# Second attention of a two-layer block: four heads side by side, softmax sums by GpSimd, the values' operand by ScalarE

## The chip, the cores and the metric

One core of a Trainium2 chip runs the whole kernel. The metric is the device time of one execution in microseconds (us); the span in the profile is the time from the first to the last instruction of the program.

## The reference, cut to what matters

The kernel computes two layers on x of 4 sequences x 1024 tokens x 128 features: attention, feed-forward, time mix, feed-forward, a second attention, experts, a single-head attention, experts. The change concerns the second attention alone:

```python
q_blhd = jnp.einsum('bld,dhk->blhk', x_bld, Wq)
latent_bll = jnp.einsum('bld,dc->blc', x_bld, Wkv_down)      # 32 per token
k_blhd = jnp.einsum('blc,chk->blhk', latent_bll, Wk_up)
v_blhd = jnp.einsum('blc,chk->blhk', latent_bll, Wv_up)
attn = jnp.einsum('bqhd,bkhd->bhqk', q_blhd, k_blhd) / jnp.sqrt(HD)   # 16 heads, HD = 64
attn = jax.nn.softmax(jnp.where(causal_mask, attn, neg_inf), axis=-1)
y_blhd = jnp.einsum('bhqk,bkhd->bqhd', attn, v_blhd)
return jnp.einsum('bqhd,hdo->bqo', y_blhd, Wout)
```

The kernel folds the up-projections into the query and output weights, so that all 16 heads share one key row set and one value per token, both of d = 32 features (the latent).

## The kernel before

The function `attention` runs twice, once in each layer, with other numbers in `cf`: the first attention has G=4 heads in a group, M=32 rows of the output bank per head and d=8 value features; the second has G=2, M=64, d=32. A step treats one group of G heads of one sequence. The second attention has 8 groups for each of 4 sequences, 32 steps; the first 4 for each, 16 steps. The loop over sequences (`over_batches`) is a hardware loop of three turns with the groups written out, and a fourth sequence written out behind it.

In a step, kb counts the 8 blocks of 128 keys. For each kb, head and half of 512 queries TensorE makes scores in one of three banks (L833, L835, with the mask on diagonal blocks at L838); ScalarE takes the exponential into `probs` (L928), which has two slots, kb even and odd. Blocks above the diagonal are left out, so kb has 1024 - 128 kb queries. Once the scores of kb are issued, TensorE multiplies the probabilities of kb-1 with the values (`values`, L855): the heads of a group stand beside each other in columns of the array and rows of `outp`, M each. The values' operand `vop` holds d columns of values, set by VectorE (L980), and, set once by GpSimd, a column of ones behind them, whose product is the sum of the softmax.

Between these, TensorE issues units that find the maxima of later groups (L806): eight narrow ones per two heads for the group after next, sixteen wide ones for the next. VectorE reduces each from PSUM (L947), or with the mask `maskw` added if it holds a diagonal block (L950). `turn_max` (L815) and a short chain on VectorE (L962 to L968) make two rows of shifts from them, which SyncE (SP) stores and loads again as rows of the query operand (L752, L754). At the end of a step VectorE copies `outp` to SBUF (L1001) and SP stores it, a transfer per head and one for the sums (L761, L763).

All order between engines is by semaphores; each engine runs its own instructions in the order written. GpSimd only fills constants here. Before the second attention it works in the projection `project`: VectorE subtracts a rounded piece from a product (L1301, inputs in PSUM and SBUF, for the latent both in SBUF), ScalarE rounds again, GpSimd subtracts that (L1317).

Of the kernel before, what the change touches and what calls it, by code (L numbers as in the profile page):

```python
# [14 lines left out]
ALU = mybir.AluOpType  # L15
# [591 lines left out]
class Cfg:  # L607
# [3 lines left out]
    def __init__(self, G, M, HR, SR, d, scale, k_per_head):  # L611
        self.G, self.M, self.HR, self.SR, self.d, self.scale, self.k_per_head = G, M, HR, SR, d, scale, k_per_head
        self.GN = 16 // G
        self.KG = G if k_per_head else 1
        self.rows = [(96 + 3 * HR if SR else 96), (98 + 3 * HR if SR else 98)]
        self.base = [96, 98] if SR else [0, 0]

def attention(nc, k, tag, cf, qp, kp, qs, ks, vsrc, o_scr, l_scr, m_scr):
# [9 lines left out]
    U = 12 * G  # L629
    MU = 12 * G + MB  # L630
# [4 lines left out]
    NARROW_U, WIDE_U = 4 * G, 8 * G  # L635
    NPC = 8 * 4

# [6 lines left out]
    with ExitStack() as st:  # L644
# [4 lines left out]
        K1 = c.sb("K1", [P, 2, KG, T], BF16)  # L649
        probs = c.sb("probs", [P, 2, G, T])  # L650
        vop = c.sb("vop", [P, 2, QT, VG, M])
        mpart = c.sb("mpart", [P, 2, G, QT])
        mrow = c.sb("mrow", [G * QT, 2, P], BF16)
        first = c.sb("first", [G * QT, P])
        osb = c.sb("osb", [P, 2, T])
        masked = c.sb("masked", [P, MB, CH], BF16)
        score = c.ps("score", [P, SB, CH])
# [12 lines left out]
        s_ms, s_passed = c.sem("shift_stored"), c.sem("sync_passed")  # L670
        s_dpassed, s_filled = c.sem("vector_passed"), c.sem("unused_maxima_filled")
        block = st.enter_context(nc.Block())

# [30 lines left out]
        def ahead(b, g, m):  # L704

            if isinstance(b, int) and b == NB - 1 and g + m >= GN:
                return None
            for _ in range(m):
                b, g = nxt(b, g)
            return b, g  # L710

        def over_batches(eng, step):
# [12 lines left out]
        def _(sp):  # L725
# [58 lines left out]
            for i in range(2):  # L784

                sp.wait_ge(s_os[i], 16 * (G + 1) * (NB * GN // 2 + 1))

        @block.gpsimd
        def _(pool):
            pool.memset(K1[SHIFT_ROW:SHIFT_ROW + 2, :, :, :], 1.0).then_inc(s_set, 1)  # L790
            pool.wait_ge(s_set, 1)
            pool.memset(vop[:], 0.0).then_inc(s_set, 1)
            pool.wait_ge(s_set, 2)
            pool.memset(vop[:, :, :, :, d:d + 1], 1.0).then_inc(s_set, 1)

        @block.tensor
        def _(pe):
            def max_unit(b, g, unit, u):
# [6 lines left out]
                pe.wait_ge(s_mxf, n * MU + u + 1)  # L805
# [3 lines left out]
            def turn_max(b, g):  # L809
                n = b * GN + g  # L810
                u = NARROW_U + WIDE_U

                pe.wait_ge(s_mxf, n * MU + u + MB)
# [27 lines left out]
            def values(b, g, kb):  # L841

                n = b * GN + g

                pe.wait_ge(s_exp, n * U + half_units(kb + 1) + SB)
                if kb == 0:
                    pe.wait_ge(s_vop, n + 1)

                    pe.wait_ge(s_oev, n + 1)
                for half in range(2):  # L850
                    lo, hi = max(half * CH, kb * P), (half + 1) * CH
                    if lo >= hi:
                        continue
                    for j in range(G):
                        last = pe.matmul(outp[M * j:M * (j + 1), half, lo - half * CH:CH],  # L855
                                         vop[:, g % 2, kb, j % VG, :], probs[:, kb % 2, j, lo:hi],
                                         start=(kb == 0), stop=(kb == (3 if half == 0 else 7)))
                last.then_inc(s_pv, 1)

            def all_max_units(b, g, units, u):  # L860
                for i, unit in enumerate(units):
                    max_unit(b, g, unit, u + i)

            pe.wait_ge(s_filled, 1)
            await_rows0(0, 0)
            all_max_units(0, 0, NARROW, 0)
            all_max_units(0, 0, WIDE, NARROW_U)
            turn_max(0, 0)
            await_rows0(0, 1)
            all_max_units(0, 1, NARROW, 0)  # L870

            def step(b, g):
# [9 lines left out]
                def next_wide():  # L882
                    i, unit = next(wide)
                    if one:
                        max_unit(*one, unit, NARROW_U + i)

# [22 lines left out]
                for _ in range(G - 1):  # L909
                    next_narrow()  # L910

            over_batches(pe, step)

        @block.scalar
        def _(act):
            act.sem_inc(s_exp, SB)

            def step(b, g):
                n = b * GN + g
                for kb in range(QT):  # L920

                    act.wait_ge(s_pv, n * 8 + kb - 1 + NPC)
                    for j in range(G):
                        for half in halves(kb):
# [3 lines left out]
                            act.activation(probs[:, kb % 2, j, lo:hi], score[:, h % SB, lo - half * CH:CH], ACT.Exp,  # L928
                                           scale=cf.scale).then_inc(s_exp, 1)

            over_batches(act, step)

        @block.vector
        def _(dve):
            dve.memset(mpart[:, 1, :, 0:4], NEG).then_inc(s_filled, 1)
            dve.sem_inc(s_mxf, MB)
            dve.sem_inc(s_oev, 1)
            dve.sem_inc(s_os[0], 16 * (G + 1))
            dve.sem_inc(s_os[1], 16 * (G + 1))

            def reduce_units(b, g, units, u):
                n = b * GN + g
                for qt, part, j in units:
                    w = min((qt + 1) * P, (part + 1) * CH) - part * CH
                    dve.wait_ge(s_mx, n * MU + u + 1)
                    if part * CH + w < (qt + 1) * P:
# [7 lines left out]

            def finish_max(b, g):
                n = b * GN + g
                u = NARROW_U + WIDE_U
# [3 lines left out]
                dve.wait_ge(s_mx, n * MU + u + MB)  # L961
                dve.tensor_copy(first[:], parts[0]).then_inc(s_mc, 1)  # L962
# [9 lines left out]

            def wide_maxima(b, g):
                reduce_units(b, g, WIDE, NARROW_U)
                finish_max(b, g)

# [5 lines left out]
            dve.wait_ge(s_set, 3)  # L982
            values(0, 0)
            reduce_units(0, 0, NARROW, 0)
            wide_maxima(0, 0)
            reduce_units(0, 1, NARROW, 0)

            def step(b, g):
                n = b * GN + g
                one, two = ahead(b, g, 1), ahead(b, g, 2)  # L990
                if one:
                    values(*one)

# [4 lines left out]

                dve.wait_ge(s_pv, n * 8 + 8 + NPC)
                dve.wait_ge(s_os[g % 2], 16 * (G + 1) * (b * (GN // 2) + g // 2 + 1))  # L1000
# [353 lines left out]
def layer1_attention(nc, k, ins, scr, xs):  # L1354
# [3 lines left out]
    with ExitStack() as outer:  # L1358
        co = Ctx(nc, outer, "a1")
        lt = co.sb("lt", [P, NT, LD])  # L1360
        with ExitStack() as wst:
# [44 lines left out]
            def load(c, sem):  # L1406
# [1513 lines left out]
```

## Time and profile before

| | |
|---|---|
| device time, median of 3 runs | 3052.63 us (3051.08 to 3052.76) |
| profiled execution | 3054.7 us, span 3052.9 us |
| busy in the span: PE / DVE / ACT / POOL | 75% / 56% / 43% / 16% |
| mean granted TensorE clock | 0.861 |

Both attentions use the same lines and tile names (`at_...`); the first runs until about 810 us, the second from 1383 to 2158 us. A row of the timeline gives start, duration, engine, line, operation, tiles, shape and count of merged instructions, and in brackets the idle time before it and what ended that.

### The profile page before, as it was taken

The page shows a single profiled execution, that of the slowest core. Times are in us where ns is not written, and L with a number is a line of the kernel's source. Part 1 is how long each engine was busy: PE and PEld are TensorE (multiplying, and loading weights), DVE is VectorE, ACT ScalarE, POOL GpSimd, SP SyncE. Part 2 cuts the span into 40 slices and gives each one's busy share as a digit, 9 for nine tenths or more (in the row PEclk, how much of TensorE's full clock was granted, in tenths as well). Part 3 has the DMA queues.
Part 4 walks back from the last instruction along what each step waited for, and adds up shares of the span by engine and source line. Part 5 has one row for each costly group of instructions (what it writes and reads, how often), then busy time and mean ns, then how long its engine had stood idle before and what let it go on. Part 6 is the DMA issues. An engine that isn't in the chain of part 4 may idle for free. (4 is left out here: it accounts for less than half of the span.)

```text
span 3052.9 us, 47721 instructions
## 1 busy us (share of the span) xinstructions
PE 2288.3 (75%) x13512; PEld 1237.1 (41%) x13512; DVE 1721.6 (56%) x5414; ACT 1303.1 (43%) x2495; POOL 487.9 (16%) x524
## 2 busy tenths in 40 slices
PE   3549999999685048777999999999676381977282
PEld 1214444444353026522444444444454270654262
DVE  3647676777235976275666656665366124666323
ACT  2406565666355545363444444544132141342140
POOL 1400000000003000051000000000044471043554
PEclk9859999999787559887999999999788595988596
DMA  4272545452120002153122221221300242000154
GB/s 131 78 142 54 99 84 102 83 102 41 39 72 3 1 8 78 22 152 85 44 60 54 52 55 44 61 55 33 122 17 29 67 142 71 1 4 20 47 142 124
DMA packets 177914, 199.90 MB, mean 65 GB/s; under 512 B 36384, under 2 KB 117920, under 8 KB 177568
## 3 DMA queue, kind: packets, MB, share of 16 engines
q1 hardware_dynamic: 160000, 173.72, 22.8%
q0 software_dynamic: 9216, 19.02, 1.9%
q10 hardware_dynamic: 8448, 4.20, 0.5%
q8 instruction: 111, 1.82, 0.3%
q14 instruction: 139, 1.14, 0.1%
HBM read 127.09 MB, written 69.76 MB: 64 GB/s over the span
## 5 line engine op out<-in xcount | busy, mean ns | idle before, releaser
L928 ACT ACTIVATE at_probs<-at_score 128x512 f32<-128x512 f32 (+3 forms) x1536 | 718.3, 491 | 693.6 <-PE at_score L838 591.7
L806 PE MATMUL at_mx<-at_K,at_Q 96*128 96x512 bf16 (+7 forms) x1536 | 515.3, 341 | 78.0 <-DMA at_K<-k 38.8
L950 DVE CUSTOM_DVE_ANT_0 at_masked<-at_mx,g_maskw 128x512 bf16<-128x512 f32 (+3 forms) x1024 | 477.4, 488 | 158.9 <-PE at_mx L806 154.2
L833 PE MATMUL at_score<-at_Q,at_K 96*128 96x512 bf16 (+7 forms) x1536 | 506.2, 330 | 32.3 <-DMA at_Q<-m 16.8
L835 PE MATMUL at_score<-at_Q,at_K 98*128 98x512 bf16 (+7 forms) x1536 | 502.6, 330 | 0.0
L947 DVE TENSOR_REDUCE at_mpart<-at_mx 128x1 f32<-128x512 f32 x512 | 352.2, 688 | 168.8 <-PE at_mx L806 167.8
L855 PE MATMUL at_outp<-at_probs,at_vop 128*32 128x512 f32 (+6 forms) x3072 | 444.3, 497 | 0.0
L806 PEld LDWEIGHTS at_mx<-at_K,at_Q 120*128 120x128 bf16 (+1 forms) x1536 | 149.5, 99 | 284.2 <-issue 64.9
L833 PEld LDWEIGHTS at_score<-at_Q,at_K 120*128 120x128 bf16 (+1 forms) x1536 | 150.4, 98 | 277.4 <-issue 121.3
L1033 POOL MEMSET n_spread<- 16x128 f32 (+1 forms) x2 | 0.7, 354 | 1429.1 <-POOLq L644 1429.1
L838 PE MATMUL at_score<-g_maskkq,g_identb 128*128 128x128 bf16 x1024 | 225.2, 220 | 0.0
L835 PEld LDWEIGHTS at_score<-at_Q,at_K 122*128 122x128 bf16 (+1 forms) x1536 | 149.3, 97 | 96.5 <-issue 5.0
L855 PEld LDWEIGHTS at_outp<-at_probs,at_vop 128*32 128x32 f32 (+1 forms) x3072 | 124.2, 122 | 137.3 <-ACT at_probs L928 71.6
L1317 POOL TENSOR_TENSOR p_pieces<-p_rest,p_pieces 128x512 bf16<-128x512 f32 (+1 forms) x72 | 85.2, 1209 | 464.1 <-ACT p_pieces L1262 464.1
L838 PEld LDWEIGHTS at_score<-g_maskkq,g_identb 128*128 128x128 bf16 x1024 | 101.4, 99 | 52.6 <-issue 3.6
L1001 DVE COPY at_osb<-at_outp 128x1024 f32<-128x1024 f32 x48 | 58.7, 1224 | 56.8 <-PE at_outp L855 55.8
L950 DVE DVE_READ_ACCUMULATOR2_ANT at_mpart<- 128x1 f32 x1024 | 85.2, 83 | 0.6
L2605 POOL DMA_INDIRECT back<-m0e_ye,m0e_target x80 | 76.6, 958 | 55.2 <-DVE m0e_ye L2596 32.0
L2605 POOL DMA_INDIRECT back<-m1e_ye,m1e_target x80 | 76.6, 958 | 54.5 <-DVE m1e_ye L2596 31.4
L1636 PE MATMUL wkv_out<-wkv_wo,wkv_y 128*128 128x128 f32 x64 | 15.0, 429 | 90.8 <-DVE b_zt L1615 54.2
L962 DVE COPY at_first<-at_mx 16x128 f32<-16x128 f32 (+1 forms) x48 | 13.4, 279 | 120.3 <-PE at_mx L815 120.3
L1936 POOL DMA_INDIRECT buf<-m1x_z,m1x_slot x64 | 66.5, 1039 | 77.4 <-DVE m1x_slot L2075 59.1
(467 smaller groups left out, 3463.6 us busy)
## 6 DMA issues: line engine op xcount, KB each, us to landing
at_Q<-q SPq DMA_DIRECT2D x192, 128.0 KB, 3.0
at_Q<-qr SPq DMA_DIRECT2D x72, 256.0 KB, 6.7
at_K<-kr SPq DMA_DIRECT2D x72, 256.0 KB, 7.8
q<-p_pieces SPq DMA_DIRECT2D x40, 384.0 KB, 3.3
at_K<-k SPq DMA_DIRECT2D x168, 64.0 KB, 2.3
buf<-g_zeros SPq DMA_DIRECT2D x32, 325.0 KB, 5.2
o<-at_osb SPq DMA_DIRECT2D x64, 128.0 KB
n_oc<-o SPq DMA_DIRECT2D x8, 1024.0 KB, 4.9
```

What stands on the lines that cost most here:

```text
L806: pe.matmul(mx[:, u % MB, 0:hi - lo], Q0[0:R, g % 4, j, qt * P:(qt + 1) * P], K0[0:R, g % 4, j % KG, lo:hi], start=True, stop=True).then_i ...
L833: pe.matmul(bank, K0[0:R0, g % 4, j % KG, kb * P:(kb + 1) * P], Q0[0:R0, g % 4, j, lo:hi], start=True, stop=False)
L835: last = pe.matmul(bank, K1[0:R1, g % 2, j % KG, kb * P:(kb + 1) * P], Q1[0:R1, g % 2, j, lo:hi], start=False, stop=not diag)
L838: last = pe.matmul(bank[:, 0:P], k.identb[:], k.maskkq[:], start=False, stop=True)
L855: last = pe.matmul(outp[M * j:M * (j + 1), half, lo - half * CH:CH], vop[:, g % 2, kb, j % VG, :], probs[:, kb % 2, j, lo:hi], start=(kb = ...
L928: act.activation(probs[:, kb % 2, j, lo:hi], score[:, h % SB, lo - half * CH:CH], ACT.Exp, scale=cf.scale).then_inc(s_exp, 1)
L947: dve.reduce_max(mpart[:, part, j, qt:qt + 1], mx[:, u % MB, 0:w], AX).then_inc(s_mxf, 1)
L950: dve.tensor_tensor_reduce(masked[:, u % MB, 0:w], mx[:, u % MB, 0:w], k.maskw[:, CH - w:CH], 1.0, NEG, ALU.add, ALU.max, mpart[:, part, j ...
L1001: dve.tensor_copy(osb[:, g % 2, :], outp[:].rearrange("p h t -> p (h t)")).then_inc(s_oev, 1)
L1317: pool.tensor_tensor(pcs[n][:, g, LO, :], rest[0:it.rows, n, :], pcs[n][:, g, MID, :], ALU.subtract).then_inc(s_lo, 1)
L1936: pool.indirect_dma_start(buf, bass.IndirectOffsetOnAxis(ap=slot[:, n, t:t + 1], axis=0), z[:, t, :], None).then_inc(s_out, 16)
L2605: pool.indirect_dma_start(back, bass.IndirectOffsetOnAxis(ap=target[:, e, t:t + 1], axis=0), ye[:, e % YR, t, :], None).then_inc(s_o[e % Y ...
```

## The change

The second attention runs with G=4 and M=32, so that a step has four heads, and there are 16 steps. With d = M the column of ones has no place. A switch `SUMS` (true where d == M, so not in the first attention) turns on another way to the sums:

- GpSimd adds the probabilities of kb = 1 to 6 into `acc`, block after block and head after head (`add_probs`); `probs` gets a third slot, and exponentials wait for the add that frees their slot.
- At the end of a step TensorE multiplies `acc`, and kb = 7 straight from `probs`, with a block of ones (`sums`), into two of the three banks of the maxima; VectorE copies them to `lsb`, and SP stores every 32nd row.
- `vop` is set by ScalarE at kb = 5 of the step before, by VectorE no more.
- The maxima's units are renumbered to make place for the sums between narrow and wide ones.

```diff
+        self.pool_sums = d == M
...
+    SUMS = cf.pool_sums
+    SU = MB if SUMS else 0
+    MU = 12 * G + SU + MB
+    NBP = 3 if SUMS else 2
+    ADDED = 6
...
-        probs = c.sb("probs", [P, 2, G, T])
+        probs = c.sb("probs", [P, NBP, G, T])
...
+        def earlier_sums(b, g):
+
+            if ahead(b, g, 1):
+                return (b * GN + g + 1) * MU + NARROW_U + SU
+            return NB * GN * MU + SU
+
+        def added(n, kb, j):
+            return (n + 1) * AU + 1 + (kb - 1) * G + j + 1
...
+                if SUMS:
+                    sp.dma_start(o_scr[ds(g * G * d, G * d), ds(first_token(b), T)], osb[:, g % 2, :]).then_inc(s_os[g % 2], 16)
+                    base, u = sum_units(b, g)
+
+                    wait(s_mxf, base + u + 2 * MB)
+                    sp.dma_start(l_scr[ds(g * G, G), ds(first_token(b), T)],
+                                 lsb[0:(G - 1) * M + 1:M, g % 2, :]).then_inc(s_os[g % 2], 16)
+                    return
...
+        def add_probs(b, g):
+
+            pool = nc.gpsimd
+            n = b * GN + g
+            for kb in range(1, ADDED + 1):
+                for j in range(G):
+                    pool.wait_ge(s_exp, n * U + half_units(kb) + len(halves(kb)) * (j + 1) + SB)
+                    if kb == 1 and j == 0:
+
+                        pool.wait_ge(s_mx, earlier_sums(b, g))
+                        pool.tensor_tensor(acc[:, :, 0:P], probs[:, 0, :, 0:P],
+                                           k.zeros[:, 0:G * P].rearrange("p (j t) -> p j t", t=P), ALU.add).then_inc(s_acc, 1)
+                    if kb > 1:
+                        pool.wait_ge(s_acc, added(n, kb - 1, j))
+                    so_far = probs[:, 0, j, P:T] if kb == 1 else acc[:, j, kb * P:T]
+                    pool.tensor_tensor(acc[:, j, kb * P:T], so_far, probs[:, kb % NBP, j, kb * P:T],
+                                       ALU.add).then_inc(s_acc, 1)
...
+            def sums(b, g):
+
+                base, u = sum_units(b, g)
+
+                pe.wait_ge(s_acc, added(b * GN + g, ADDED, G - 1))
+                for half in range(2):
+                    bank = mx[:, (u + half) % MB, :]
+
+                    pe.wait_ge(s_mxf, base + u + half + 1)
+                    for j in range(G):
+                        last = pe.matmul(bank[M * j:M * (j + 1), :], ones[:], acc[:, j, half * CH:(half + 1) * CH],
+                                         start=True, stop=(half == 0))
+                    if half == 1:
+                        for j in range(G):
+                            last = pe.matmul(bank[M * j:M * (j + 1), CH - P:CH], ones[:],
+                                             probs[:, (QT - 1) % NBP, j, T - P:T], start=False, stop=True)
+                    last.then_inc(s_mx, 1 + half * (SU - 2))
...
                 for _ in range(G - 1):
                     next_narrow()
+                if SUMS:
+                    sums(b, g)
...
+            def set_values(b, g):
+                act.sem_inc(s_apassed, 1)
+                act.activation(vop[:, g % 2, :, :, 0:d], vsrc(b, g), ACT.Copy).then_inc(s_vop, 1)
...
-                    act.wait_ge(s_pv, n * 8 + kb - 1 + NPC)
+                    act.wait_ge(s_pv, n * 8 + (kb - 1 if kb < 2 or not SUMS else max(kb - 2, 0)) + NPC)
+                    if SUMS and kb == 1:
+
+                        act.wait_ge(s_mx, earlier_sums(b, g))
+                    if SUMS and kb == 5 and ahead(b, g, 1):
+                        set_values(*ahead(b, g, 1))
                     for j in range(G):
+                        if SUMS and kb == 0:
+
+                            act.wait_ge(s_acc, added(n - 1, ADDED, j))
+                        if SUMS and kb >= 3:
+
+                            act.wait_ge(s_acc, added(n, max(kb - 3, 1), j))
...
+                for half in range(2 if SUMS else 0):
+                    base, u = sum_units(b, g)
+                    dve.wait_ge(s_mx, base + u + half + 1)
+                    dve.tensor_copy(lsb[:, g % 2, half * CH:(half + 1) * CH],
+                                    mx[:, (u + half) % MB, :]).then_inc(s_mxf, 1 + half * (SU - 2))
...
-        cf = Cfg(G=2, M=64, HR=0, SR=0, d=LD, scale=0.125, k_per_head=False)
+        cf = Cfg(G=4, M=32, HR=0, SR=0, d=LD, scale=0.125, k_per_head=False)
```

GpSimd's fill of the whole of `vop` falls away in the second attention, a small fill of `ones` comes in.

## Rows read from the trace of the kernel before

**Rows 1.** Busy time by stretch: us, PE, PEld, DVE, ACT, POOL; clock, DMA, GB/s.
```profile
1459.00:1482.00 23.00, 22.77 (x140) 10.01 (x139) 14.70 (x47) 11.43 (x25) 0.00 (x0) 1.00 0.17 48
```

**Rows 2.** Timeline of VectorE, the copy of the output bank (first, then second attention).
```profile
371.35 1.23 DVE L1001 COPY at_osb<-at_outp 128x1024 f32<-128x1024 f32 x1
412.30 1.23 DVE L1001 COPY at_osb<-at_outp 128x1024 f32<-128x1024 f32 x1
448.52 1.22 DVE L1001 COPY at_osb<-at_outp 128x1024 f32<-128x1024 f32 x1
...
1458.90 1.23 DVE L1001 COPY at_osb<-at_outp 128x1024 f32<-128x1024 f32 x1
1481.88 1.22 DVE L1001 COPY at_osb<-at_outp 128x1024 f32<-128x1024 f32 x1
...
2155.62 1.23 DVE L1001 COPY at_osb<-at_outp 128x1024 f32<-128x1024 f32 x1 [17.40 <-PE at_outp L855]
```

**Rows 3.** Timeline of PE, start of the second attention.
```profile
1391.37 1.33 PE L806 MATMUL at_mx<-at_K,at_Q 96*128 96x512 bf16 x3 [19.03 <-DMA at_Q<-q]
1392.90 10.39 PE L806 MATMUL at_mx<-at_K,at_Q 96*128 96x384 bf16 x21 [0.20 <-DVE at_mpart L950]
...
1406.15 1.33 PE L806 MATMUL at_mx<-at_K,at_Q 96*128 96x512 bf16 x3 [1.54 <-DVEq L971]
...
1410.11 0.61 PE L833 MATMUL at_score<-at_Q,at_K 96*128 96x512 bf16 x1 [0.22 <-issue]
```

**Rows 4.** Timeline of PE, one step of the first attention.
```profile
411.20 0.38 PE L833 MATMUL at_score<-at_Q,at_K 120*128 120x512 bf16 x1
...
422.23 1.92 PE L855 MATMUL at_outp<-at_probs,at_vop 128*32 128x512 f32 x16
...
447.51 0.39 PE L833 MATMUL at_score<-at_Q,at_K 120*128 120x512 bf16 x1
```

**Rows 5.** Timeline of POOL in the projection before the second attention.
```profile
1317.63 3.38 POOL L1317 TENSOR_TENSOR p_pieces<-p_rest,p_pieces 128x512 bf16<-128x512 f32 x3 [4.04 <-ACT p_pieces L1262]
```

**Rows 6.** Views of lines 1317 and 1301: count, ns min/median/max, first and last start.
```profile
L1317 POOL TENSOR_TENSOR p_pieces<-p_rest,p_pieces x72: 1141/1155/1606, 50.4 to 1378.8; 128x512 bf16<-128x512 f32 x48, 32x512 bf16<-32x512 f32 x24
...
L1301 DVE TENSOR_TENSOR p_rest<-p_bank,p_pieces x48: 680/692/693, 44.9 to 1375.3; 128x512 f32<-128x512 f32 x48
L1301 DVE TENSOR_TENSOR p_rest<-p_rot,p_pieces x16: 678/680/680, 49.9 to 140.8; 32x512 f32<-32x512 f32 x16
L1301 DVE TENSOR_TENSOR p_rest<-p_lat,p_pieces x8: 1451/1482/1492, 1310.0 to 1376.3; 32x512 f32<-32x512 f32 x8
```

**Rows 7.** Timeline of ACT, the same step of the first attention.
```profile
411.89 0.60 ACT L928 ACTIVATE at_probs<-at_score 128x512 f32<-128x512 f32 x1 [1.45 <-PE at_score L838]
...
418.57 1.04 ACT L928 ACTIVATE at_probs<-at_score 128x512 f32<-128x512 f32 x2 [0.16 <-PE at_score L835]
...
425.23 0.87 ACT L928 ACTIVATE at_probs<-at_score 128x512 f32<-128x512 f32 x2 [0.27 <-PE at_score L835]
```

**Rows 8.** Timeline of PE, two idle stretches in the feed-forward layers.
```profile
869.75 1.09 PE L495 MATMUL ffn_turned<-g_ident,ffn_ring 128*128 128x128 f32 x4 [3.15 <-DVE ffn_ring L465]
...
1215.04 0.63 PE L495 MATMUL ffn_turned<-g_ident,ffn_ring 128*128 128x128 f32 x4 [3.16 <-DVE ffn_ring L465]
```

**Rows 9.** Busy time and granted clock behind those two, columns as in rows 1.
```profile
869.70:873.00 3.30, 3.25 (x7) 1.92 (x8) 0.66 (x2) 2.09 (x3) 0.00 (x0) 0.50 0.00 0
873.00:876.00 3.00, 3.00 (x5) 1.23 (x4) 0.00 (x0) 0.97 (x3) 0.00 (x0) 0.53 0.00 0
...
1215.00:1219.00 4.00, 3.96 (x13) 2.08 (x14) 0.64 (x2) 3.72 (x5) 0.00 (x0) 1.00 0.02 7
```

**Rows 10.** View of line 928: table loads of ACT, columns as in rows 6.
```profile
L928 ACT ACT_TABLE_LOAD  x6: 1283/1283/1283, 146.6 to 1788.8; - x6
```

**Rows 11.** DMA issues: count, KB each, median us from issue to landing.
```profile
at_Q<-q SPq DMA_DIRECT2D x192, 128.0 KB, 3.0
at_Q<-qr SPq DMA_DIRECT2D x72, 256.0 KB, 6.7
```

More of the change, by code:

```diff
@@ L629, in attention @@
     U = 12 * G
-    MU = 12 * G + MB
+    SUMS = cf.pool_sums
[3 more added lines that the diff above has]
+    ADDED = 6
+    AU = 1 + ADDED * G
     NARROW = [(qt, 0, j) for qt in (3, 2, 1, 0) for j in range(G)]
@@ L635, in attention @@
     NARROW_U, WIDE_U = 4 * G, 8 * G
+    WIDE_AT = NARROW_U + SU
     NPC = 8 * 4
@@ L655, in attention @@
         osb = c.sb("osb", [P, 2, T])
+        if SUMS:
+            acc = c.sb("acc", [P, G, T])
+            ones = c.sb("ones", [P, 32])
+            lsb = c.sb("lsb", [P, 2, T])
         masked = c.sb("masked", [P, MB, CH], BF16)
@@ L671, in attention @@
         s_dpassed, s_filled = c.sem("vector_passed"), c.sem("unused_maxima_filled")
+        s_acc, s_apassed = c.sem("probs_added"), c.sem("scalar_passed")
+        STORES = 2 if SUMS else G + 1
         block = st.enter_context(nc.Block())
@@ L710, in ahead, with sum_units @@
             return b, g
+        def sum_units(b, g):
+            if ahead(b, g, 2):
+                return (b * GN + g + 2) * MU, NARROW_U
+            return NB * GN * MU, MB * (g - (GN - 2))
+        def earlier_sums(b, g):
[4 more added lines that the diff above has]
+            return (n + 1) * AU + 1 + (kb - 1) * G + j + 1
         def over_batches(eng, step):
@@ L784, in _ @@
             for i in range(2):
-                sp.wait_ge(s_os[i], 16 * (G + 1) * (NB * GN // 2 + 1))
+                sp.wait_ge(s_os[i], 16 * STORES * (NB * GN // 2 + 1))
+        def add_probs(b, g):
[13 more added lines that the diff above has]
+                                       ALU.add).then_inc(s_acc, 1)
         @block.gpsimd
@@ L791, in _ @@
             pool.wait_ge(s_set, 1)
+            if SUMS:
+                pool.memset(ones[:], 1.0).then_inc(s_set, 2)
+                pool.sem_inc(s_acc, AU)
+                over_batches(pool, add_probs)
+                return
             pool.memset(vop[:], 0.0).then_inc(s_set, 1)
@@ L797, in _, with max_unit @@
         def _(pe):
-            def max_unit(b, g, unit, u):
+            def max_unit(b, g, unit, u, off=0):
                 qt, part, j = unit
@@ L803, in max_unit, with turn_max @@
                 lo, hi = part * CH, min((qt + 1) * P, (part + 1) * CH)
-                pe.wait_ge(s_mxf, n * MU + u + 1)
+                pe.wait_ge(s_mxf, n * MU + u + 1 + off)
                 pe.matmul(mx[:, u % MB, 0:hi - lo], Q0[0:R, g % 4, j, qt * P:(qt + 1) * P],
                           K0[0:R, g % 4, j % KG, lo:hi], start=True, stop=True).then_inc(s_mx, 1)
-            def turn_max(b, g):
+            def turn_max(b, g, off=0):
                 n = b * GN + g
-                u = NARROW_U + WIDE_U
-                pe.wait_ge(s_mxf, n * MU + u + MB)
+                u = WIDE_AT + WIDE_U
+                pe.wait_ge(s_mxf, n * MU + u + MB + off)
                 for part in range(2):
@@ L855, in values, with all_max_units @@
                         last = pe.matmul(outp[M * j:M * (j + 1), half, lo - half * CH:CH],
-                                         vop[:, g % 2, kb, j % VG, :], probs[:, kb % 2, j, lo:hi],
+                                         vop[:, g % 2, kb, j % VG, :], probs[:, kb % NBP, j, lo:hi],
                                          start=(kb == 0), stop=(kb == (3 if half == 0 else 7)))
                 last.then_inc(s_pv, 1)
-            def all_max_units(b, g, units, u):
+            def sums(b, g):
[12 more added lines that the diff above has]
+                    last.then_inc(s_mx, 1 + half * (SU - 2))
+            def all_max_units(b, g, units, u, off):
                 for i, unit in enumerate(units):
-                    max_unit(b, g, unit, u + i)
+                    max_unit(b, g, unit, u + i, off)
+            if SUMS:
+                pe.sem_inc(s_mx, 2 * SU)
+                pe.wait_ge(s_set, 3)
             pe.wait_ge(s_filled, 1)
             await_rows0(0, 0)
-            all_max_units(0, 0, NARROW, 0)
-            all_max_units(0, 0, WIDE, NARROW_U)
-            turn_max(0, 0)
+            all_max_units(0, 0, NARROW, 0, 2 * SU)
+            all_max_units(0, 0, WIDE, WIDE_AT, SU)
+            turn_max(0, 0, SU)
             await_rows0(0, 1)
-            all_max_units(0, 1, NARROW, 0)
+            all_max_units(0, 1, NARROW, 0, SU)
             def step(b, g):
@@ L884, in next_wide @@
                     if one:
-                        max_unit(*one, unit, NARROW_U + i)
+                        max_unit(*one, unit, WIDE_AT + i)
                 def next_narrow():
@@ L910, in step @@
                     next_narrow()
+                if SUMS:
+                    sums(b, g)
             over_batches(pe, step)
@@ L927, in step @@
                             act.wait_ge(s_st, n * U + h + 1)
-                            act.activation(probs[:, kb % 2, j, lo:hi], score[:, h % SB, lo - half * CH:CH], ACT.Exp,
+                            act.activation(probs[:, kb % NBP, j, lo:hi], score[:, h % SB, lo - half * CH:CH], ACT.Exp,
                                            scale=cf.scale).then_inc(s_exp, 1)
+            if SUMS:
+                set_values(0, 0)
             over_batches(act, step)
@@ L935, in _, with reduce_units @@
             dve.memset(mpart[:, 1, :, 0:4], NEG).then_inc(s_filled, 1)
-            dve.sem_inc(s_mxf, MB)
+            dve.sem_inc(s_mxf, MB + 2 * SU)
             dve.sem_inc(s_oev, 1)
-            dve.sem_inc(s_os[0], 16 * (G + 1))
-            dve.sem_inc(s_os[1], 16 * (G + 1))
-            def reduce_units(b, g, units, u):
+            dve.sem_inc(s_os[0], 16 * STORES)
+            dve.sem_inc(s_os[1], 16 * STORES)
+            def reduce_units(b, g, units, u, off=0):
                 n = b * GN + g
@@ L944, in reduce_units @@
                     w = min((qt + 1) * P, (part + 1) * CH) - part * CH
-                    dve.wait_ge(s_mx, n * MU + u + 1)
+                    dve.wait_ge(s_mx, n * MU + u + 1 + off)
                     if part * CH + w < (qt + 1) * P:
@@ L953, in reduce_units, with finish_max @@
                     u += 1
-            def finish_max(b, g):
+            def finish_max(b, g, off):
                 n = b * GN + g
-                u = NARROW_U + WIDE_U
+                u = WIDE_AT + WIDE_U
                 parts = [mx[0:G * QT, (u + part) % MB, 0:P] for part in range(2)]
                 larger = mx[0:G * QT, u % MB, P:2 * P]
-                dve.wait_ge(s_mx, n * MU + u + MB)
+                dve.wait_ge(s_mx, n * MU + u + MB + off)
                 dve.tensor_copy(first[:], parts[0]).then_inc(s_mc, 1)
@@ L971, in finish_max, with wide_maxima @@
                 dve.sem_inc(s_mxf, MB)
-            def wide_maxima(b, g):
-                reduce_units(b, g, WIDE, NARROW_U)
-                finish_max(b, g)
+            def wide_maxima(b, g, off=0):
+                reduce_units(b, g, WIDE, WIDE_AT, off)
+                finish_max(b, g, off)
             def values(b, g):
@@ L982, in _ @@
             dve.wait_ge(s_set, 3)
[L983 to L986, printed above, removed]
+            if not SUMS:
+                values(0, 0)
+            reduce_units(0, 0, NARROW, 0, 2 * SU)
+            wide_maxima(0, 0, SU)
+            reduce_units(0, 1, NARROW, 0, SU)
             def step(b, g):
@@ L991, in step @@
                 if one:
-                    values(*one)
+                    if not SUMS:
+                        values(*one)
                     dve.wait_ge(s_mr[g % 2], 16 * (b * (GN // 2) + g // 2 + 1))
@@ L999, in step @@
                 dve.wait_ge(s_pv, n * 8 + 8 + NPC)
-                dve.wait_ge(s_os[g % 2], 16 * (G + 1) * (b * (GN // 2) + g // 2 + 1))
+                dve.wait_ge(s_os[g % 2], 16 * STORES * (b * (GN // 2) + g // 2 + 1))
                 dve.tensor_copy(osb[:, g % 2, :], outp[:].rearrange("p h t -> p (h t)")).then_inc(s_oev, 1)
+                for half in range(2 if SUMS else 0):
[3 more added lines that the diff above has]
+                                    mx[:, (u + half) % MB, :]).then_inc(s_mxf, 1 + half * (SU - 2))
             over_batches(dve, step)
```

## The prediction

> **What bounds the kernel now.** I read the busy time of the engines over single steps of the two attentions first, then the vector engine's copy of the output bank as a marker of steps, then the timelines of TensorE and ScalarE inside one step, then GpSimd's adds and what ran beside them, and last the granted clock after idle stretches and the start of the second attention.
>
> In a step of the second attention TensorE is busy for 22.77 of 23 us, GpSimd for nothing [rows 1]. The marker comes every 22.98 us there, for two heads; in the first attention, which already has G=4 and M=32, every 36.22 us, for four [rows 2]. So four heads cost 45.96 us in the second attention and 36.22 in the first, and that first attention is a full model of the new order of work on TensorE, ScalarE and VectorE: the same number of scores, maxima and exponentials for each group of four heads. What it lacks is the sums, since with d=8 the column of ones fits beside the values.
>
> The stretch to be replaced runs from the first score at 1410.11 [rows 3] to the copy at 2155.62 [rows 2]: 745.5 us, 32 steps.
>
> **Products with values.** Two full halves for four heads take 1.92 us in the first attention [rows 4]; for two heads in the second they take as many columns, so half of these passes goes away. This is inside the 45.96 to 36.22 and is not counted again. Without anything else a step for four heads would be 36.2.
>
> **Sums on TensorE.** Per step, two products per head with the ones over 512 columns and one over 128. Four heads side by side over two halves are 1.92 [rows 4], a quarter of a half is 0.24: 2.2 us. They stand in TensorE's queue between the last values and the first score of the next group, and wait for the last add. Behind that wait stand all scores of the next group, and for these wait the exponentials, and for those the adds. So the adds are a link of a ring, not cover work.
>
> **Adds on GpSimd.** Per step one add of 4x128 columns and, for kb=1 to 6, four of 896, 768, 640, 512, 384 and 256: 512 + 4x3456 = 14,336 columns, that is 28 times 512. The nearest row is the projection's subtraction over 128x512: three in a row take 3.38 us, the last alone 1.155, so they start (3.38-1.155)/2 = 1.11 us apart [rows 5]. That gives 31.1 us. It has one bf16 input where the new adds have two of fp32, and a size near the mean of the new ones (573 columns), so the split between a fixed cost and a cost per column hardly matters. Upper bound: the longest subtraction, 1.606 [rows 6], in all of them is 45 us; lower bound: the vector engine's rate for such an operation, 0.69 [rows 6], is 19 us, and then the adds would be hidden. I take 31.1. No row has an add with two fp32 inputs: the Trainium skill, GPSIMD Engine Reference, section "Elementwise — side-by-side cycle accounting", gives 4497 ns for one over 2048 columns, which as an estimate is 31.5 us for a step.
>
> **The ring.** GpSimd can begin when the exponentials of kb=1, head 0 are done, which is the tenth of a step. In the model step the first score starts at 411.20 [rows 4] and the tenth exponential ends at 418.57+0.60 = 419.17 [rows 7]: 7.97 us. There the vector engine first had to do its 1.23 us copy of the output (412.30, [rows 2]) ahead of the maxima; now that copy falls into TensorE's wait, and only the copy of the second half of the sums, some 0.6 us as half of that, stands ahead. I take 7.3, between the ten exponentials at 0.60 and a start of 0.69 (6.7) and 7.97. Then 31.1 of adds: with three buffers of probabilities ScalarE runs ahead of them (in the model it has finished kb=2, head 0 14.6 us after the first score, at 425.23+0.60 [rows 7], when GpSimd gets there at 7.3+8.9 = 16.2, and it stays ahead), so GpSimd doesn't starve. Then 2.2 of sums, and two hand-overs between engines at 0.16 each [rows 7]. Sum: 7.3 + 31.1 + 2.2 + 0.3 = 40.9.
>
> TensorE has its own work of the step done after 447.51-411.20 = 36.3 [rows 4], less the 0.6 saved: 35.7. The adds end at 38.5. So TensorE idles for about 2.8 us in each step, in front of the sums.
>
> **The clock.** After idle time TensorE may come back at the lower of its two levels, 1.2 GHz. An idle of 3.15 us was followed by a granted clock of 0.50 and 0.53 over 6.3 us, which loses 0.5x3.3 + 0.47x3.0 = 3.1 us of TensorE work; an idle of 3.16 in the same helper was followed by 1.00 [rows 8, 9]. The sums and the first scores, which would run slow, are in the ring. Bounds 0 and 3.1; with one row of each kind so near to 2.8 I take the middle, 1.5. Step: 42.4 us.
>
> The Trainium skill, TensorE: Matmul & The Clock Gate, section "HAM oscillation — how this bites in real kernels", tells of a kernel that waits ahead of each tile, goes cold at every tile and pays for the warm-up every time. By it all steps pay; by the rows about half.
>
> **Edits that I cost at nothing.** The values' operand on ScalarE: one copy of 256 columns per step, less than the 0.60 of an exponential over 512 [rows 7], at most with two table loads of 1.28 [rows 10]; it stands at kb=5, and what hides it is that kb=6 and 7 are waited for by adds that come to kb=6 only near 36 us. Without that cover it is 0.4 to 3 us per step. The two copies of the sums on VectorE fall ahead of maxima of the next step and are in the 7.3. On SP the store of the sums now waits for these copies, with the rows for two groups ahead and the next shift behind it; those have most of a step to spare. The loop's turn on GpSimd lies in the 7 us in which it has nothing to add.
>
> **Start, turns, end.** The maxima of the first group take from 1391.37 to 1406.15, of which 24 units are 11.9 us, and the narrow ones of the second group 1406.15 to 1410.11 [rows 3]. Units double: 11.9 + 3.9 = 15.8 more. Loads of the query rows double to 256 KB; landing goes from 3.0 us to at most the 6.7 of such a load [rows 11], less nearly 1 us of fills that GpSimd no longer does: 2.2 more. Together 18. The turn of the loop over batches costs 412.30-371.35-36.22 = 4.7 us in the model [rows 2]; two of them are 9.4. The last step has no wide maxima beside its scores: about 1 less. At the end the 1.23 us copy lies under the wait and the copy of sums is half of that: 1 less with its stores.
>
> **Sum.** New stretch: 15x42.4 + 41.4 + 9.4 = 686.8 us. Change: 686.8 - 745.5 + 18 - 1 = -41.7. The profiled execution took 3054.7 with a span of 3052.9; the median of the runs is 3052.63, 0.07% below the first. Taken off the median: 3011 us, 1.4% faster.
>
> **Rivals.**
> First, the clock falls in every step, as the page on the clock would have it: 3.1 in place of 1.5, 16x1.6 = 26 us more, 3037. For it: 2.8 us of idle recur at the same place in each step. Against it: the row of 3.16 us. Chance 0.17.
>
> Second, the adds are hidden. If they are 4 us shorter, or TensorE's own work is that much longer, the step is 36.2+2.2 = 38.4 with no idle: 16x4.0 = 64 less, 2947. For it: the lower bound of an add. Against it: 72 subtractions with none under 1.141 [rows 6]. Chance 0.08.
>
> Third, slower: GpSimd and VectorE hold each other up. Subtractions took up to 1.606 in place of 1.155, and an operation of VectorE with both inputs in SBUF that came beside them 1.48 in place of 0.68 [rows 6]. The attention has 32 masked maxima per step that read the mask from SBUF; at 0.45 each that is 14 us per step, 3011+230 = 3241. It decides from 41.7/16 = 2.6 us per step, an add of 1.20 per 512 columns in place of 1.11; slower adds for any reason do the same. Against it: the 48 operations of VectorE with one input in PSUM and one in SBUF, which ran beside the same subtractions, never took more than 0.693 [rows 6], and the masked maxima are of that kind; the one operation of the step with its input in SBUF is the copy that the change takes off VectorE. Chance 0.18, mostly for adds a tenth slower than the row.
>
> That four heads would not run side by side is excluded by the first attention.
>
> **Chances and range.** Forecast with clock and adds near what I took 0.57 (2975 to 3030), clock in all steps 0.17, hidden 0.08, slower 0.18. Some 0.2% (6 us) is about what a measurement of this kernel can tell from no change. The range takes in the first rival and the near ends of the other two: 2960 to 3062. Faster 0.78, within 0.2% 0.04, slower 0.18.
>
> **What would show it.** Markers 42 us apart; GpSimd busy for 31 of them; an idle of 2 to 4 us on TensorE ahead of the sums, released by GpSimd; a granted clock below 1.00 right behind it in some steps; the masked maxima as long as before. I am wrong if an add over 512 columns is over 1.2 us or under 1.0, if TensorE never waits for GpSimd, or if the exponentials wait for an add in the middle of a step.

## Result and the profile after

The change made the kernel slower by a little: 3061.42 us (3056.26 to 3063.93) against 3051.08 (3046.33 to 3055.43) in runs on one chip, a ratio of 1.003 with a 95% interval of 1.0019 to 1.0042. The forecast was 3011, in a range of 2960 to 3062 whose upper end had been set to take in the near end of the slower rival; the measured time lies just inside it, on the other side of no change. The profiled execution took 3060.6 with a span of 3058.8, 5.9 us more than before. From GpSimd's first fill of the second attention (1382.89 before, 1379.59 after, in its timelines) to TensorE's first product behind that attention (2178.32, 2180.10) it took 795.4 us and takes 800.5: nearly all of the difference lies in that stage.

One step of the changed kernel, first TensorE's timeline from the end of one step to the next sums, which answers to [rows 4]:

```profile
1737.98 0.34 PE L864 MATMUL at_mx<-at_K,at_Q 96*128 96x128 bf16 x3
1743.87 3.64 PE L928 MATMUL at_mx<-at_acc,at_ones 128*32 128x512 f32 x16 [5.54 <-POOL at_acc L838]
1747.27 0.66 PE L932 MATMUL at_mx<-at_probs,at_ones 128*32 128x128 f32 x8
1747.87 0.61 PE L891 MATMUL at_score<-at_Q,at_K 96*128 96x512 bf16 x1
...
1790.25 1.08 PE L928 MATMUL at_mx<-at_acc,at_ones 128*32 128x512 f32 x4 [5.53 <-POOL at_acc L838]
```

Then ScalarE's (as [rows 7]), with the tenth exponential as the first of the pair at 1755.32, and GpSimd's (as [rows 5]):

```profile
1749.04 0.60 ACT L1024 ACTIVATE at_probs<-at_score 128x512 f32<-128x512 f32 x1 [11.47 <-PE at_score L896]
1749.98 5.18 ACT L1024 ACTIVATE at_probs<-at_score 128x512 f32<-128x512 f32 x8 [0.34 <-PE at_score L893]
1755.32 1.04 ACT L1024 ACTIVATE at_probs<-at_score 128x512 f32<-128x512 f32 x2 [0.16 <-PE at_score L893]
...
1774.50 0.41 ACT L1001 ACTIVATE at_vop<-a_lt 128x256 f32 x1
...
1783.69 0.28 ACT L1024 ACTIVATE at_probs<-at_score 128x128 f32<-128x128 f32 x1 [0.54 <-POOL at_acc L838]
```

```profile
1756.10 1.27 POOL L833 TENSOR_TENSOR at_acc<-at_probs,g_zeros 128x512 f32<-128x512 f32 x1 [12.38 <-PE at_mx L864]
1757.33 8.21 POOL L838 TENSOR_TENSOR at_acc<-at_probs 128x896 f32<-128x896 f32 x4
1765.50 24.61 POOL L838 TENSOR_TENSOR at_acc<-at_acc,at_probs 128x768 f32<-128x768 f32 x20
```

The reader can walk the ring in these three: sums 1743.87 to the first score at 1747.87, 4.0 us; to the end of the tenth exponential at 1755.32+0.60 = 1755.92, 8.05; a hand-over to 1756.10, 0.18; adds to 1765.50+24.61 = 1790.11, 34.0; a hand-over to 1790.25, 0.14. Together 46.4, which is 1790.25-1743.87. (GpSimd's 12.38 us of idle are put down to a matmul of the maxima that had long been done; the add starts 0.18 behind the exponential that it needs.)

Busy time and granted clock by stretch of that step (us, PE, PEld, DVE, ACT, POOL; clock, DMA share, GB/s; as [rows 1, 9]), and the adds by form between 1600 and 2000 (count, busy us, mean ns of one, idle before):

```profile
1738.00:1743.80 5.80, 0.32 (x7) 0.15 (x3) 2.08 (x7) 0.00 (x0) 5.72 (x8) 0.90 0.22 90
1743.80:1747.00 3.20, 3.13 (x16) 0.82 (x20) 0.69 (x1) 0.00 (x0) 0.00 (x0) 0.50 0.00 0
1747.00:1750.00 3.00, 3.00 (x19) 1.09 (x12) 1.22 (x2) 0.61 (x2) 0.00 (x0) 0.59 0.00 0
1750.00:1753.00 3.00, 3.00 (x17) 1.43 (x16) 2.74 (x7) 2.67 (x5) 0.00 (x0) 1.00 0.38 118
```

```profile
L838 POOL TENSOR_TENSOR at_acc<-at_probs 128x896 f32<-128x896 f32 x36 | 73.9, 2083 | 0.0
...
L838 POOL TENSOR_TENSOR at_acc<-at_acc,at_probs 128x512 f32<-128x512 f32 x32 | 39.8, 1271 | 0.0
...
L838 POOL TENSOR_TENSOR at_acc<-at_acc,at_probs 128x256 f32<-128x256 f32 x36 | 24.9, 719 | 0.0
```

GpSimd works to the end of TensorE's idle, and TensorE comes back at a granted clock of 0.50, its 1.2 GHz. An add over 512 columns is 1.271 us long, where the projection's subtraction was 1.155 [rows 6].

VectorE's copies (as [rows 2]), the view of the masked maxima (ns min/median/max), and the start of the stage (as [rows 3]):

```profile
1739.27 1.23 DVE L1101 COPY at_osb<-at_outp 128x1024 f32<-128x1024 f32 x1
1745.86 0.69 DVE L1105 COPY at_lsb<-at_mx 128x512 f32<-128x512 f32 x1 [5.37 <-PE at_mx L928]
1748.07 0.69 DVE L1105 COPY at_lsb<-at_mx 128x512 f32<-128x512 f32 x1 [1.52 <-PE at_mx L932]
```

```profile
L1048 DVE CUSTOM_DVE_ANT_0 at_masked<-at_mx,g_maskw x1024: 279/486/693, 174.4 to 2091.5; 128x512 bf16<-128x512 f32 x43, 128x384 bf16<-128x384 f32 x43, 128x128 bf16<-128x128 f32 x43, 128x256 bf16<-128x256 f32 x42
```

```profile
1389.08 3.24 PE L864 MATMUL at_mx<-at_K,at_Q 96*128 96x512 bf16 x6 [20.06 <-DMA at_Q<-q]
...
1415.41 7.19 PE L864 MATMUL at_mx<-at_K,at_Q 96*128 96x512 bf16 x16 [1.54 <-DVEq L1069]
1422.83 0.61 PE L891 MATMUL at_score<-at_Q,at_K 96*128 96x512 bf16 x1 [0.23 <-issue]
...
2154.78 3.64 PE L928 MATMUL at_mx<-at_acc,at_ones 128*32 128x512 f32 x16 [5.57 <-POOL at_acc L838]
```

The sixteen sums of the stage start between 1467.24 and 2154.78: 15 steps of 45.8 us on average, the longest 47.2, where 43.0 were forecast (14 of 42.4, one of 41.4, 9.4 for the loop's turns).

### The profile page after: what moved, and what is told of

Same layout as the page of the kernel before. It is cut to its first block and busy times, and to the rows that moved or that the text cites. A ratio compares the mean times of both kernels' runs of the same rounds, so it can differ in the third digit from the quotient of the medians.

```text
span 3058.8 us, 48939 instructions
## 1 busy us (share of the span) xinstructions
PE 2201.3 (72%) x13864; PEld 1204.7 (39%) x13864; DVE 1702.8 (56%) x5334; ACT 1301.6 (43%) x2511; POOL 1031.1 (34%) x923
## 5 line engine op out<-in xcount | busy, mean ns | idle before, releaser
L838 POOL TENSOR_TENSOR at_acc<-at_acc,at_probs 128x768 f32<-128x768 f32 (+4 forms) x320 | 393.6, 1268 | 0.0
L913 PE MATMUL at_outp<-at_probs,at_vop 128*32 128x512 f32 (+3 forms) x3072 | 298.2, 494 | 6.2 <-ACT at_probs L1024 6.1
L838 POOL TENSOR_TENSOR at_acc<-at_probs 128x896 f32<-128x896 f32 x64 | 131.4, 2082 | 0.0
L928 PE MATMUL at_mx<-at_acc,at_ones 128*32 128x512 f32 x256 | 57.3, 1046 | 88.5 <-POOL at_acc L838 88.5
L913 PEld LDWEIGHTS at_outp<-at_probs,at_vop 128*32 128x32 f32 x3072 | 73.7, 109 | 106.6 <-ACT at_probs L1024 61.6
L833 POOL TENSOR_TENSOR at_acc<-at_probs,g_zeros 128x512 f32<-128x512 f32 x16 | 20.3, 1268 | 229.0 <-PE at_mx L864 184.7
```

Source lines behind the costliest of these rows:

```text
L838: pool.tensor_tensor(acc[:, j, kb * P:T], so_far, probs[:, kb % NBP, j, kb * P:T], ALU.add).then_inc(s_acc, 1)
```

## The experiments

All are the changed kernel with one thing altered; "before" is the kernel before on the same chip. A step is told between the starts of two sums.

**Adds of one column.** Is the ring through GpSimd what sets the step, and is the rest of the change worth what the first attention promised? The 24 adds of kb = 1 to 6 keep their order and waits and leave out all columns but one.

```diff
-pool.tensor_tensor(acc[:, j, kb * P:T], so_far, probs[:, kb % NBP, j, kb * P:T],
+pool.tensor_tensor(acc[:, j, kb * P:kb * P + 1], so_far[:, 0:1], probs[:, kb % NBP, j, kb * P:kb * P + 1],
...
```

> The 24 adds of a step are cut to one column each, in the same order and with the same waits (the sums are then not those of the softmax). Ring theory (step = adds 34.0 + hand-overs 0.3 + first score to tenth exponential 8.05 + sums at the low clock 4.0 = 46.4): adds of some 5 us are hidden, the step becomes TensorE's own work with the sums, 35.7 + 2.2 = about 38, so 16 x 8 = 128 us less than the changed kernel, about 2933 us, clock 1.00 in the steps. Rival (the new start of the attention, the third slot or the doubled loads cost the time, adds are cover): within 15 us of the changed kernel, about 3050 to 3061.

Measured: 2940.21 us, ratio 0.9633 (0.9613 to 0.9653). TensorE's timeline, then one stretch by windows:

```profile
1617.88 1.92 PE L929 MATMUL at_mx<-at_acc,at_ones 128*32 128x512 f32 x16 [0.43 <-DVE at_mpart L1049]
...
1656.11 1.92 PE L929 MATMUL at_mx<-at_acc,at_ones 128*32 128x512 f32 x16 [0.43 <-DVE at_mpart L1049]
```

```profile
1500.00:1576.00 76.00, 74.66 (x600) 35.56 (x596) 56.25 (x175) 45.48 (x98) 11.45 (x50) 1.00 0.25 66
```

A step is 38.2 us, TensorE doesn't wait for GpSimd, and the clock is 1.00 in that stretch. So four heads side by side and the sums cost what the prediction took for them (36.2 and 2.2), and the whole loss hangs on the length of the adds.

**Fewer adds.** GpSimd leaves kb=6, or kb=5 and 6, to TensorE, which multiplies their probabilities with the ones. The sums stay complete; the exponentials of kb=0 now wait for the earlier sums in place of the last add.

```diff
-    ADDED = 6
+    ADDED = 5      # the second kernel: 4
...
-                        for j in range(G):
-                            last = pe.matmul(bank[M * j:M * (j + 1), CH - P:CH], ones[:],
-                                             probs[:, (QT - 1) % NBP, j, T - P:T], start=False, stop=True)
+                        for kb in range(ADDED + 1, QT):
+                            for j in range(G):
+                                last = pe.matmul(bank[M * j:M * (j + 1), kb * P - CH:CH], ones[:],
+                                                 probs[:, kb % NBP, j, kb * P:T], start=False, stop=(kb == QT - 1))
...
```

> The add of kb=6 is taken from GpSimd (4 x 0.68 = 2.7 us per step); TensorE multiplies kb=6 with the ones at the end, 256 columns for four heads, about 0.45 us. Ring theory: step 46.0 - 2.7 + 0.45 to 0.9 (low clock) = 43.8 to 44.2, 16 times, so 29 to 36 us less than the changed kernel, 3025 to 3032, with TensorE's idle ahead of the sums at 5.5 - 2.7 = 2.8 us; if that idle no longer lowers the clock, 2.3 us per step less again, about 2990. Rival (TensorE's own order sets the step): no gain, 0.45 x 16 = 7 us slower, 3068.

> The adds of kb=5 and 6 are taken from GpSimd (4 x (0.95 + 0.68) = 6.5 us per step); TensorE multiplies both with the ones, 640 columns, about 1.1 us. Ring theory: adds end 27.5 + 7.5 = 35 us after the first score, no later than TensorE's own 35.7, so no idle, clock 1.00, step 35.7 + 2.2 + 1.1 = 39.0, 16 x 6.9 = 110 us less than the changed kernel, about 2950, faster than both. Rival (TensorE's own order sets the step): 18 us slower than the changed kernel, 3079.

Measured without kb=6: 3021.56, ratio 0.9897 (0.9877 to 0.9917), 15 steps of 43.6 on average. TensorE's timeline in three steps, then the windows behind the idle of each:

```profile
1465.00 1.92 PE L928 MATMUL at_mx<-at_acc,at_ones 128*32 128x512 f32 x16 [2.79 <-POOL at_acc L838]
...
1640.22 3.15 PE L928 MATMUL at_mx<-at_acc,at_ones 128*32 128x512 f32 x16 [2.76 <-POOL at_acc L838]
...
1683.38 3.64 PE L928 MATMUL at_mx<-at_acc,at_ones 128*32 128x512 f32 x16 [2.80 <-POOL at_acc L838]
```

```profile
1465.00:1468.00 3.00, 3.00 (x35) 1.22 (x36) 0.98 (x2) 0.00 (x0) 0.00 (x0) 1.00 0.43 175
...
1640.20:1643.20 3.00, 2.98 (x20) 0.83 (x24) 0.69 (x1) 0.00 (x0) 0.00 (x0) 0.60 0.43 175
...
1683.30:1687.00 3.70, 3.62 (x20) 1.02 (x24) 0.69 (x1) 0.00 (x0) 0.00 (x0) 0.50 0.36 146
```

This kernel has the very idle that the prediction counted on, 2.8 us. The clock falls to 0.50 around the sums behind it in 15 of the 16 steps; only behind the first, at 1465.00, does it stay at 1.00. The step that follows these fast sums is 41.7 us, and the next nine without a turn of the loop are 43.0 to 44.2.

Measured without kb=5 and 6: 2968.99, ratio 0.9728 (0.9708 to 0.9748), faster than both kernels. First a stretch by windows, then TensorE's timeline:

```profile
1600.00:1740.00 140.00, 137.28 (x1113) 64.74 (x1105) 97.97 (x302) 80.43 (x175) 103.42 (x64) 1.00 0.21 53
```

```profile
1625.19 1.92 PE L928 MATMUL at_mx<-at_acc,at_ones 128*32 128x512 f32 x16 [0.43 <-DVE at_mpart L1046]
1626.93 1.48 PE L933 MATMUL at_mx<-at_probs,at_ones 128*32 128x384 f32 x24
...
1664.84 1.92 PE L928 MATMUL at_mx<-at_acc,at_ones 128*32 128x512 f32 x16 [0.43 <-DVE at_mpart L1046]
```

Here the adds end before TensorE comes to the sums. TensorE is busy for 137.28 of 140 us at full clock, and a step is 39.65, 44.6 at the loop's turns.

**A busy wait.** What does the lower clock cost by itself? TensorE does 80 products into a free bank of the maxima where it idled.

```diff
+                pe.wait_ge(s_mxf, base + u + 1)
+                for _ in range(80):
+                    pe.matmul(mx[:, u % MB, 0:P], k.identb[:], k.maskkq[:], start=True, stop=True)
```

> TensorE makes 80 bf16 products of 128 columns (4.5 us at 2.4 GHz) into a bank that the sums overwrite, in the place where it idles 5.5 us ahead of them; the adds and all results stay. Clock theory: the granted clock stays at 1.00 through the sums and first scores, sums take 2.2 in place of 4.0, the first scores 0.6 less, step 43.6 in place of 46.0, 16 x 2.4 = 38 us less than the changed kernel, about 3023. Rival (the low clock is only a mark of the wait, the adds set all): 3061 as before; if the extra products outlast the adds, slower.

Measured: 3030.93, ratio 0.9925 (0.9905 to 0.9944). Timeline of TensorE:

```profile
1641.83 4.64 PE L924 MATMUL at_mx<-g_maskkq,g_identb 128*128 128x128 bf16 x80 [0.40 <-DVE at_mpart L1051]
1646.87 1.92 PE L931 MATMUL at_mx<-at_acc,at_ones 128*32 128x512 f32 x16 [0.40 <-POOL at_acc L838]
...
1690.49 1.92 PE L931 MATMUL at_mx<-at_acc,at_ones 128*32 128x512 f32 x16 [0.38 <-POOL at_acc L838]
```

The sums take half their time, and a step is 43.6 where the changed kernel's steps without a turn average 45.8 (the last left aside): the lower clock costs 2.2 us per step, some 30 us in all.

**Adds by themselves, twice.** Why is an add longer than the projection's subtraction? Both kernels run adds on GpSimd ahead of the stage, while it has nothing else to do.

```diff
+                for i in range(4):
+                    pool.tensor_tensor(pf[:, i, :], z, z, ALU.add).then_inc(s_probe, 1)
+                for i in range(4):
+                    pool.tensor_tensor(pb[:, 1 + i, :], z, pb[:, 0, :], ALU.subtract).then_inc(s_probe, 1)
+                for i in range(3):
+                    pool.tensor_tensor(pb[:, 5 + i, :], z, z, ALU.add).then_inc(s_probe, 1)
...
+                for j in range(G):
+                    pool.tensor_tensor(pf[:, j, 0:CH], pf[:, j, 0:CH], pg[:, j, 0:CH], ALU.add).then_inc(s_probe, 1)
...
```

> Eleven adds over 128x512 run on GpSimd one after another while it has nothing else to do ahead of the second attention: four fp32+fp32 to fp32, four fp32-bf16 to bf16 (the form of the projection's subtraction), three fp32+fp32 to bf16. Theory of the form: the first are 1.23 us apart as in the attention, the second 1.11 as in the projection, so the operands' type makes the difference. Rival, the attention's waits and register work on GpSimd's queue make it: all eleven 1.11 to 1.12 apart. Rival, port contention with VectorE in the attention: as the second. The rest of the kernel is the changed one, 3061 us.

> Sixteen adds of two fp32 inputs on GpSimd ahead of the second attention, while it has nothing else to do, over data of zeros: four over 512 columns in place with a second tile, four over 512 columns with both inputs at different places of one tile, four over 256 and four over 896 columns in place. Before, two inputs from one and the same place were 1.00 us apart for 512 columns, in the attention 1.23. Theory of the operands (two different places cost more reads than one): 1.23, 1.23, 0.68 and 2.04 apart, as in the attention. Rival (what else runs in the attention, such as the writes of ScalarE and reads of TensorE, slows the adds): 1.00, 1.00, about 0.5 and 1.75.

Measured: 3055.42 and 3060.17 us, one run each. GpSimd's timeline of the first, then of the second (start, time from the first to the end of the last):

```profile
1379.59 4.03 POOL L854 TENSOR_TENSOR at_pf<-g_zeros 128x512 f32<-128x512 f32 x4
1383.58 4.48 POOL L856 TENSOR_TENSOR at_pb<-g_zeros,at_pb 128x512 bf16<-128x512 f32 x4
1388.02 3.03 POOL L858 TENSOR_TENSOR at_pb<-g_zeros 128x512 bf16<-128x512 f32 x3
```

```profile
1389.74 4.93 POOL L854 TENSOR_TENSOR at_pf<-at_pf,at_pg 128x512 f32<-128x512 f32 x4
...
1399.65 2.77 POOL L859 TENSOR_TENSOR at_pg<-at_pg,at_pf 128x256 f32<-128x256 f32 x4
1402.49 8.17 POOL L862 TENSOR_TENSOR at_pf<-at_pf,at_pg 128x896 f32<-128x896 f32 x4
```

The first fitted neither theory: the two fp32 inputs of its adds were one and the same place, and they start 1.00 us apart, whether they write fp32 or bf16. Its subtractions with one input in bf16 are 1.11 apart, as in [rows 5]. With two places of fp32 adds are 1.22 apart outside the attention and 1.23 in it (the median of those over 512 columns). So the operands make the add longer, and hardly anything that runs beside it in the attention. Whether a subtraction with two places of fp32 would take 1.22 as well, no run shows. 896 columns start 2.03 apart and 256 columns 0.68: 2.11 ns per column and 0.144 us per instruction, so 25 adds over 14,336 columns are 25x0.144 + 30.2 = 33.9 us, which the step shows as 34.0.

**Values' operand on VectorE again**, at the start of a step as in the kernel before, and in another kernel behind the wide maxima, beside the adds.

```diff
-                    if SUMS and kb == 5 and ahead(b, g, 1):
-                        set_values(*ahead(b, g, 1))
...
-                    if not SUMS:
-                        values(*one)
+                    values(*one)      # the second kernel: behind wide_maxima(*one)
```

> The values' operand is set by VectorE at the start of a step again, not by ScalarE. There GpSimd has no adds to do, so both theories expect no contention; the operation of 0.28 us stands ahead of the maxima: 0 to 0.3 us per step, 3061 to 3066. If ScalarE's copy had cost anything in the ring, faster: below 3055.

> The same operation on VectorE, but after the wide maxima, in the middle of the step, while GpSimd adds. Port theory (its input and output lie in SBUF, as with the projection's operations that took 0.8 to 1.5 us beside GpSimd): it takes 0.6 to 2.1 us in place of 0.28, and one add per step gets up to 0.45 longer, 16 x 0.45 = 7 us slower at most, 3061 to 3068. Rival (no contention): 0.28 us and adds of unchanged length, 3061.

Measured at the start of a step: 3061.04, ratio 1.0032 (1.0021 to 1.0042), the changed kernel's time; its steps average 45.8 too. So the move to ScalarE is worth nothing against that place. Beside the adds: 3128.04, ratio 1.0252 (1.0233 to 1.0272), far off what both theories gave. VectorE's operation and GpSimd's adds at that time, from their timelines:

```profile
1656.37 10.64 DVE L1074 TENSOR_SCALAR at_vop<-a_lt 128x256 f32 x1 [0.36 <-DVE at_mrow L1062]
1666.93 0.68 DVE L1044 CUSTOM_DVE_ANT_0 at_masked<-at_mx,g_maskw 128x512 bf16<-128x512 f32 x1
```

```profile
1654.60 12.26 POOL L838 TENSOR_TENSOR at_acc<-at_acc,at_probs 128x640 f32<-128x640 f32 x10
1669.71 0.99 POOL L838 TENSOR_TENSOR at_acc<-at_acc,at_probs 128x384 f32<-128x384 f32 x1 [2.86 <-ACT at_probs L1022]
```

The operation, 0.29 us elsewhere, ends at 1667.01, when the run of ten adds has ended (1666.86) and GpSimd waits for an exponential; so do all 15 of these operations that meet adds, 0.15 us behind the last add of a run. The maxima stand behind it on VectorE, and the steps grow to 50.2 on average.

## Why the prediction was wrong

**Mechanism.** The ring is right: without the length of the adds a step is 38.2, as forecast (38.4), with TensorE as its bound. The rival of hidden adds did not come by itself; the kernel with GpSimd adding kb=1 to 4 alone makes it true.

**The step that failed first: the adds, 31.1 us.** They are 34.0. The nearest row was a subtraction with one bf16 input, and the prediction set that difference aside and said that the split between fixed cost and cost per column hardly matters. The adds by themselves show that the operands were the error: 1.22 us per 512 columns in place of 1.11, 2.9 us per step. Over 16 steps that is 46 us, more than the whole forecast gain of 41.7. The third rival's bound (it decides from 1.20 per 512 columns) held, by its clause on slower adds for any reason; its own mechanism did not occur in the changed kernel, where the masked maxima take 279/486/693 ns after 278/485/693 before. The split was no error for a row of that size (28 times 1.22 is 34.2, near the 34.0), but it was one for the estimate of 31.5 beside it, which scaled one add of 2048 columns: that counts the 0.144 us of an instruction 7 times, where a step has 25 adds, 2.6 us too little.

**The second: the clock, 1.5 us.** The middle of 0 and 3.1 rested on one row of each kind in another helper [rows 9]. Here the clock fell in every step behind 5.5 us of idle in the changed kernel, and in 15 of 16 behind the forecast 2.8 in the kernel without kb=6: the first rival. It costs 2.2 us per step (busy wait). In the step shown it is seen in the sums, 4.0 in place of the forecast 2.2, and in the first ten exponentials, 8.05 in place of 7.3; the busy wait has 2.1 and 7.3 there. The rule of the Trainium skill that the prediction weighed (TensorE: Matmul & The Clock Gate, section "HAM oscillation — how this bites in real kernels": cold at every tile) agrees with the trace of the changed kernel, at a granted clock of 0.50 behind each of its 16 waits.

**What was over-estimated.** The two turns of the loop, taken at 4.7 each, cost 5.0 where TensorE is the bound (44.64 against 39.65 in the kernel without kb=5 and 6); in the changed kernel the steps with a turn are 47.2 and 47.0 against 45.8, probably since a part falls into the idle, which no run tests. The start: the first score is 12.7 us later than before in a stage that began 3.3 earlier, 16 where 18 were forecast. (The landing of the query rows in that 18, 3.7 less nearly 1, is 2.7 and not 2.2, which makes it 18.5.)

**The account** of the 15 steps, 687.5 us against a forecast of 644.4: adds 15x2.9 = 43.5; clock 15x(2.2-1.5) = 10.5; turns 2x1.3-9.4 = -6.8; the last step, 1.9 shorter than the others where 1.0 was taken, -0.9; the rest of the ring (43.6 in the busy wait against 34.0+7.3+2.2+0.3 = 43.8), 15x(-0.2) = -3. That is 43.3 where 43.1 are to be explained, of 46.8 for the whole stage (5.1 slower in place of 41.7 faster). That the adds alone come to as much is luck: the clock's 10.5 and the three terms behind it cancel.

**What was right.** The masked maxima and the copy on ScalarE (0.41 us) cost nothing, and GpSimd does not starve. One exponential of kb=7 waits 0.54 us for an add, which the text had named as a sign of error; it stands 6 us ahead of the end of the adds and sets nothing.

## What to carry to other kernels

Price an operation by a row with the same types and places of its operands; where there is none, work out the price at which the sign turns, and where the nearest row is within a tenth of it, don't forecast a sign firmly. Before work goes to a slower engine, see whether it closes a ring with the engine that bounds the kernel, and give it only as much as ends before that engine comes to the result: two of GpSimd's six key blocks given back turned 0.3% slower into 2.7% faster. An idle of TensorE in a ring costs its own length and then the slow return, here 2.2 us behind each idle.

## What the runs showed of the hardware that was not expected

How long an addition or subtraction on GpSimd takes depends on its inputs: over 128x512 they start 1.00 us apart with both inputs the same fp32 place, 1.11 with one fp32 and one bf16 (a subtraction), 1.22 with two fp32 places.

An operation of VectorE from SBUF to SBUF that met a run of GpSimd's adds took 10.64 us in place of 0.29 (the median of the 16 in that kernel was 10.73, the longest 14.42): it waited out the whole run, and the adds kept their length (1.255 us over 512 columns, 1.273 in the changed kernel, by their means). The Trainium skill, SBUF — State Buffer, section "Who interferes with whom", says that VectorE in a two-port mode contends with GpSimd, and that whichever engine issues second blocks for the other's whole instruction. In this trace VectorE blocked for several instructions, of 1 to 2 us each, and the measurement decides. The rule of the Trainium skill in the same section, that an operation of VectorE with at most one input in SBUF, outside the two-port modes, doesn't contend, agrees with the masked maxima (279/486/693 ns). The operation that blocked has but one input in SBUF too; whether it ran in a two-port mode, no run shows.
